# Attention A's last part: roots of the variances on GpSimd in halves, a second projection with the layer-norm weight in it, three weight pieces decoded ahead instead of four

## The chip, the cores and the metric

The kernel runs on the 8 cores of one Trainium2 chip. Two cores share one batch entry; there is no exchange between cores. A time is the device time of the slowest core in microseconds (us). In a core, five engines run their own queues in order and meet only at semaphores: TensorE (PE; its weight loads are PEld), VectorE (DVE), ScalarE (ACT), GpSimd (POOL) and SyncE (SP), which issues most DMAs. ScalarE can issue DMAs too.

## The reference

`x` is (4, 512, 256). Four blocks follow one another, each on a layer norm of the running `x`:

```
x = x + attn_a(layernorm(x))     # 16-wide tokens, two window branches of 8, convolution, projection
x = x + ffn(layernorm(x))        # gate, up, down with 4-bit weights that are decoded in the kernel
x = x + attn_b(layernorm(x))     # 16 heads, rotary, causal
x = x + ffn(layernorm(x))
```

The part that is changed is the end of `attn_a`:

```
att = concatenate([x1, x2], -1) @ proj_w + proj_b          # 16 values a token
mu, var = att.mean(-1), ((att - mu) ** 2).mean(-1)
normed = (att - mu) * rsqrt(var + 1e-5) * ln_w + ln_b
tok = tok + normed, then transposed (0, 2, 1) and reshaped
```

The feed-forward weights come as codes and scales; each value is a code's value times a scale.

## The kernel before

The program has four stages with a barrier of all engines after each: `prepare()` (attention A and the first part of the decoding), `feed_forward` (first), attention B, `feed_forward` (last, on half of the rows). Only the first two matter here.

**Attention A** holds 512 rows in four tiles of 128 rows (`X[:, j]`, `xna[:, j]`). VectorE takes the statistics of each tile (L714), GpSimd raises the four variances to the power -1/2 in one instruction of 128x4 (L514), VectorE normalises (L731), TensorE transposes (L596) and multiplies (L606, L615). Products, scores and softmax follow on VectorE with sums on TensorE (L647). ScalarE's queue begins with four loads (`shifted`, `conv`, `bd1`, `bd2`, L533 to L539), SyncE's with the four tiles of `x` (L464) and then constants, weights, codes and scales. VectorE waits for the first three loads of ScalarE before L723.

**The end of attention A.** VectorE subtracts its mean from the projection (`bdp`, and the bias row `pb_`; L763 to L766) and writes the bias out wide as `pb_wide`. TensorE puts the bias into banks 2 and 3 (L690) and adds the projection of the branches (`brt`, L697), so `att` comes with mean zero. For each half ScalarE squares `att` out of PSUM (L582) and copies it (L583); GpSimd multiplies the copy by `ln_w` (L526); VectorE sums the squares over 16 columns (L849) into `v16`, 64 columns in all. It then takes the root itself for all 64 columns, with a first guess from the bits (L853) and three rounds of three instructions (L856 to L858), multiplies (L864), and adds the normalised rows with `ln_b` (L867), which GpSimd had added to them (L521, after the last product of VectorE). Each tile is stored to `scratch` by SyncE in 64-byte pieces (L493), and loaded back in the other order into `a_back` (L498) once both stores of its half have landed. `add_attention(n)` adds it to half n of `X` (L446): half 0 at the end of `prepare`, half 1 at the start of the feed-forward stage.

**The weights** come in 12 pieces, `PIECES[n]` = (matrix, quarter), in the order gate, up, down of quarter 0, then of quarter 1, and so on. A piece takes on VectorE five instructions for the codes (`decode_codes`, L354 to L358) and one for the values (`decode_values`, L370), on ScalarE the f16 part (`weight_hi`, L389), on VectorE the remainder (`weight_lo`, L394). Two buffers `mag` and `wf` alternate. The first `EARLY` = 4 pieces are decoded in `prepare`, the other 8 in the feed-forward stage at the steps of `LATE_AT`.

**The first feed-forward stage** has 16 steps. In step i, TensorE multiplies gate and up (L979, 12 matmuls of 512 columns) and then `down(i - 2)` (L1005, 8 matmuls of 256 columns on `ih` and 4 on `il`), which needs the halves `ih` (ScalarE, L946) and `il` (VectorE, L1056) of `inter`. VectorE's step i is: codes and values of the piece in `LATE_AT` (if i is in it), remainder of the piece of step i - 1 (if there was one), `inter_lo(i - 1)` (L1056), and the product `inter(i)` (L1078).

## Time and profile before

| | |
|---|---|
| median of 2 runs (lowest, highest) | 277.93 us (277.39, 278.47) |
| the profiled execution, its own time | 276.98 us |
| span of its slowest core, core 6 | 275.2 us |
| spans of the 8 cores | 272.0 to 275.2 us |
| busy on core 6 (share of the span) | PE 225.2 us (82%), DVE 183.6 us (67%), ACT 97.8 us (36%), POOL 40.1 us (15%) |

The span runs from the first to the last instruction of a core; the time of the execution is 1.8 us longer. Engines overlap, so busy times don't add up; a share says nothing about which engine a stage waits for. On core 6, `prepare` runs from 0 to 85.1 us with its barrier, the first feed-forward stage to about 158.8 us. The clock of TensorE is granted in two levels; the page gives it as a share of full speed.

### The profile page before, as it was taken

The page shows a single profiled execution, that of the slowest core. Times are in us where ns is not written, and L with a number is a line of the kernel's source. Part 1 is how long each engine was busy: PE and PEld are TensorE (multiplying, and loading weights), DVE is VectorE, ACT ScalarE, POOL GpSimd, SP SyncE. Part 2 cuts the span into 40 slices and gives each one's busy share as a digit, 9 for nine tenths or more (in the row PEclk, how much of TensorE's full clock was granted, in tenths as well). Part 3 has the DMA queues.
Part 4 walks back from the last instruction along what each step waited for, and adds up shares of the span by engine and source line. Part 5 has one row for each costly group of instructions (what it writes and reads, how often), then busy time and mean ns, then how long its engine had stood idle before and what let it go on. Part 6 is the DMA issues. An engine that isn't in the chain of part 4 may idle for free. (4 is left out here: it accounts for less than half of the span.)

```text
span 275.2 us, 4131 instructions; the slowest of 8 cores (272.0 to 275.2 us)
## 1 busy us (share of the span) xinstructions
PE 225.2 (82%) x1556; PEld 157.7 (57%) x1556; DVE 183.6 (67%) x377; ACT 97.8 (36%) x161; POOL 40.1 (15%) x38
## 2 busy tenths in 40 slices
PE   8399999950006999999999859897999975899993
PEld 3179999930002746655666426352567763588883
DVE  1649999989967799999974658685245453242332
ACT  1055000240122453554644011554256681232230
POOL 1100000412002000000000041314337470100000
PEclk9969999996555899999999999998599999599999
DMA  3945930000913100000000000214200000000001
GB/s 94 244 135 145 235 135 0 0 0 8 99 45 142 53 0 4 0 0 2 0 1 2 0 5 9 79 27 116 33 0 3 3 3 0 1 2 0 2 0 38
DMA packets 17256, 11.46 MB, mean 42 GB/s; under 512 B 9554, under 2 KB 14802, under 8 KB 17234
## 3 DMA queue, kind: packets, MB, share of 16 engines
q1 hardware_dynamic: 16660, 10.88, 16.3%
q10 hardware_dynamic: 576, 0.32, 0.4%
q8 instruction: 12, 0.20, 0.3%
q14 instruction: 8, 0.07, 0.1%
HBM read 9.80 MB, written 1.38 MB: 41 GB/s over the span
## 5 line engine op out<-in xcount | busy, mean ns | idle before, releaser
L979 PE MATMUL banks<-row_memory,w_hi 128*128 128x256 f16 (+1 forms) x264 | 57.3, 329 | 0.0
L254 PE MATMUL banks<-w_hi 128*128 128x512 f16 x70 | 22.7, 473 | 30.4 <-PEq L882 25.3
L1005 PE MATMUL banks<-w_hi,arena 128*128 128x256 f16 x192 | 35.0, 273 | 0.1
L979 PEld LDWEIGHTS banks<-row_memory,w_hi 128*128 128x128 f16 x264 | 26.5, 100 | 14.4 <-ACT row_memory L932 0.9
L939 ACT ACTIVATE arena<-banks,c_ge 128x512 f32<-128x512 f32 x24 | 16.5, 686 | 45.0 <-PE banks L979 45.0
L979 PE MATMUL banks<-row_memory,w_lo 128*128 128x256 f16 (+1 forms) x132 | 32.4, 328 | 0.0
L1056 DVE TENSOR_TENSOR arena<-arena 128x512 f16<-128x512 f32 x24 | 16.6, 690 | 23.4 <-ACT arena L946 23.1
L254 PEld LDWEIGHTS banks<-w_hi 128*128 128x128 f16 x70 | 7.8, 117 | 40.7 <-issue 35.9
L647 PE MATMUL banks<-arena,con 128*128 128x128 f32 x208 | 25.0, 275 | 0.0
L1528 DVE TENSOR_REDUCE nmax<-banks 128x1 f32<-128x512 f32 (+1 forms) x32 | 16.3, 554 | 12.2 <-PE banks L1388 12.2
L647 PEld LDWEIGHTS banks<-arena,con 128*128 128x128 f32 x208 | 24.0, 192 | 0.0
L1258 POOL TENSOR_TENSOR arena<-arena 128x640 f16<-128x640 f32 (+1 forms) x16 | 21.1, 1332 | 19.4 <-ACT arena L1300 19.3
L1005 PE MATMUL banks<-w_lo,arena 128*128 128x256 f16 x96 | 22.4, 272 | 0.0
L389 ACT ACTIVATE w_hi<-wf 128x1024 f16<-128x1024 f32 x12 | 12.7, 1057 | 27.0 <-DVE wf L370 27.0
L1005 PEld LDWEIGHTS banks<-w_hi,arena 128*128 128x128 f16 x192 | 18.7, 98 | 4.8 <-ACT arena L946 0.7
L1078 DVE SCALAR_TENSOR_TENSOR arena<-arena,c_in,banks 128x512 f32<-128x512 f32 x24 | 17.8, 743 | 4.3 <-PE banks L979 4.3
L979 PEld LDWEIGHTS banks<-row_memory,w_lo 128*128 128x128 f16 x132 | 13.3, 101 | 8.3
L242 POOL TENSOR_TENSOR rstd<-veps,half_neg 128x2 f32<-128x2 f32 (+1 forms) x4 | 3.3, 829 | 100.6 <-DVE veps L235 100.6
L394 DVE TENSOR_TENSOR w_lo<-wf,w_hi 128x1024 f16<-128x1024 f32 x12 | 14.7, 1222 | 2.7 <-ACT w_hi L389 2.7
L946 ACT CAST arena<-arena 128x512 f16<-128x512 f32 x24 | 14.6, 609 | 3.5 <-DVE arena L1078 3.4
L370 DVE SCALAR_TENSOR_TENSOR wf<-mag,rpow,arena 128x1024 f32<-128x1024 f16 x12 | 15.4, 1284 | 0.4
L1293 ACT ACTIVATE arena<-banks 128x640 f32<-128x640 f32 x16 | 11.2, 700 | 10.5 <-PE banks L1414 10.5
(166 smaller groups left out, 357.9 us busy)
## 6 DMA issues: line engine op xcount, KB each, us to landing
arena<-in_b_qkv_t SPq DMA_DIRECT2D x1, 1280.0 KB, 6.6
arena<-in_gate_scale_t SPq DMA_DIRECT2D x4, 256.0 KB
arena<-in_up_scale_t SPq DMA_DIRECT2D x4, 256.0 KB
arena<-in_down_scale_t SPq DMA_DIRECT2D x4, 256.0 KB
con<-in_consts SPq DMA_DIRECT2D x1, 529.0 KB, 14.7
row_memory<-in_x SPq DMA_DIRECT2D x4, 128.0 KB, 5.3
row_memory<-in_x_rows SPq DMA_DIRECT2D x1, 512.0 KB, 14.3
scratch<-arena SPq DMA_DIRECT2D x4, 128.0 KB, 4.8
```

Of the source, the lines that this page charges most:

```text
L254: nc.tensor.matmul(o, w_hi[0][:, F - P:F], w_hi[0][:, F - ROWS:F], start=True, stop=True)
L370: nc.vector.scalar_tensor_tensor(wf[n % 2][:].rearrange("p (e n) -> p e n", e=2), mag[n % 2][:], rpow2[:, m:m + 1], g, ALU.mult, ALU.mult) ...
L394: nc.vector.tensor_tensor(piece_of(w_lo, n), values_of(n), piece_of(w_hi, n), ALU.subtract).then_inc(s["weight_lo_ready"], 1)
L647: ins = nc.tensor.matmul(o, ident, prod[br][:, x_, 2 * n:2 * n + 2].rearrange("p g b -> p (g b)"), start=x_ == 0, stop=stage < 2 and x_ == ...
L939: nc.scalar.activation(gl[i % 2], gate_bank(i), ACT.Gelu_apprx_tanh, scale=c_ge[:, 0:1]).then_inc(s["gelu_ready"], 1)
L946: nc.scalar.copy(ih[i % R], inter[i % R]).then_inc(s["inter_hi_ready"], 1)
L979: ins = nc.tensor.matmul(o[:, g * rows:(g + 1) * rows][:, cols], w[:, c:c + P], xx[:, kt, cols], start=n == 0, stop=n == 3 * KT - 1)
L1005: ins = nc.tensor.matmul(down_tile(j), v[i % R][:, g * rows + j * P:g * rows + (j + 1) * P], w[:, c:c + D], start=False, stop=end and v is ...
L1056: nc.vector.tensor_tensor(il[i % R], inter[i % R], ih[i % R], ALU.subtract).then_inc(s["inter_lo_ready"], 1)
L1078: nc.vector.scalar_tensor_tensor(inter[i % R], gl[i % 2], c_in[:, 0:1], up_bank(i), ALU.mult, ALU.mult).then_inc(s["inter_ready"], 1)
L1258: nc.gpsimd.tensor_tensor(pl[n % PR][:, mine], pt[n % PR][:, mine], ph[n % PR][:, mine], ALU.subtract).then_inc(s["b_plo_ready"], 1)
L1528: nc.vector.tensor_reduce(nmax[:, QT * n + t:QT * n + t + 1], bank(score_base(n), ring)[:, o:o + w], AX.X, ALU.max, negate=True).then_inc( ...
```

## The change: what it does

- ScalarE waits for the first tile of `x` before its four loads. The statistics and the roots of the four tiles are taken in two halves (two GpSimd instructions of 128x2 in place of one of 128x4).
- GpSimd adds `ln_b` to the normalised rows as soon as they are transposed, not after VectorE's last product.
- VectorE also makes `bdp_w` (`bdp` times `ln_w`) and a weighted wide bias `pb_wide_w`; TensorE puts the weighted bias into banks 0 and 1 and runs eight more matmuls, so that `att * ln_w` stands in PSUM. ScalarE's copy and GpSimd's multiplication by `ln_w` are gone.
- The root of `v16` is taken by GpSimd in two instructions of 128x32, in place of VectorE's ten. `decode_values(1)` now stands ahead of the wait for them.
- ScalarE issues the third and fourth store, ahead of `weight_hi(1)`.
- `EARLY` is 3: piece 3 moves to step 0 of the feed-forward stage, and `LATE_AT` has nine steps.

```diff
-EARLY = 4
+EARLY = 3
...
-        LATE_AT = dict(zip((0, 2, 4, 5, 7, 8, 10, 11), range(EARLY, len(PIECES))))
+        LATE_AT = dict(zip((0, 1, 3, 4, 5, 7, 8, 9, 11), range(EARLY, len(PIECES))))
...
-                    for j in range(RT):
+                    for j in range(QT):
                         dst = scratch[:, j * P * CH:(j + 1) * P * CH].rearrange("c (p w) -> p c w", w=CH)
                         sp.wait_ge(s["a_tok_ready"], j + 1)
...
-                    pool.wait_ge(s["a_product"], WG * 4)
                     xt3 = xna[:].rearrange("p j (t c) -> p (j t) c", c=CH)
...
+                    TH = RT * CH // 2
                     for m in range(2):
-                        pool.wait_ge(s["a_att_out"], m + 1)
-                        a3 = att[:, m * RT * D // 2:(m + 1) * RT * D // 2].rearrange("p (t c) -> p t c", c=CH)
-                        nc.gpsimd.tensor_tensor(a3, a3, lw.unsqueeze(1).broadcast_to([P, RT * CH // 2, CH]), ALU.mult
-                                                ).then_inc(s["a_weighted"], 1)
+                        h = slice(m * TH, (m + 1) * TH)
+                        pool.wait_ge(s["a_att_var"], m + 1)
+                        nc.gpsimd.tensor_tensor(r16[:, h], v16[:, h], half_neg[:, 0:1].broadcast_to([P, TH]), ALU.pow
+                                                ).then_inc(s["a_att_rstd"], 1)
...
+                    act.wait_ge(s["a_x_in0"], 16)
                     act.dma_start(shifted[:].rearrange("p a b c -> p (a b c)"), a_shifted_blocks
...
-                        nc.scalar.copy(att[:, h], bank(2 + m)).then_inc(s["a_att_out"], 1)
+                    t4 = tok.rearrange("p (j c w) -> p j c w", j=RT, c=CH)
+                    for j in range(QT, RT):
+                        act.wait_ge(s["a_tok_ready"], j + 1)
+                        act.dma_start(scratch[:, j * P * CH:(j + 1) * P * CH].rearrange("c (p w) -> p c w", w=CH), t4[:, j]
+                                      ).then_inc(s[f"a_stored{j // QT}"], 16)
                     for n in range(1, EARLY):
                         weight_hi(act, n)
...
+                    for m in range(2):
+                        nc.tensor.matmul(bank(m), ident, pb_wide_w, start=True, stop=False, skip_group_check=True)
                     pe.wait_ge(s["a_branch_t_out"], 1)
                     pe.wait_ge(s["a_second_t_out"], 1)
...
+                    for first, weights, ready in ((2, bdp, "a_proj_ready"), (0, bdp_w, "a_weighted_ready")):
+                        for j in range(RT):
...
+                        link(nc.vector.tensor_tensor(pb_w[:], pb_, lw, ALU.mult))
+                        nc.vector.tensor_tensor(bdp_w[:], bdp[:], lw.unsqueeze(1).broadcast_to([P, WIN, CH]), ALU.mult)
+                        for wide_, row in ((pb_wide[:], pb_), (pb_wide_w, pb_w[:])):
...
-                    link(nc.vector.tensor_scalar(r16[:].bitcast(i32), v16[:].bitcast(i32), -0.5, float(0x5F3759DF),
-                                                 ALU.mult, ALU.add))
-                    for _ in range(3):
-                        link(nc.vector.scalar_tensor_tensor(t16[:], r16[:], -0.5, r16[:], ALU.mult, ALU.mult))
-                        link(nc.vector.tensor_tensor(t16[:], t16[:], v16[:], ALU.mult))
-                        link(nc.vector.scalar_tensor_tensor(r16[:], t16[:], 1.5, r16[:], ALU.add, ALU.mult))
-
+                        link(nc.vector.tensor_reduce(v16[:, h], half_of(att2, m), AX.X, ALU.add))
+                        nc.vector.tensor_scalar(v16[:, h], v16[:, h], 1.0 / CH, EPS, ALU.mult, ALU.add
+                                                ).then_inc(s["a_att_var"], 1)
+
+                    decode_values(dve, 1)
                     dve.wait_ge(s["a_xn_biased"], 1)
                     for m in range(2):
                         h = slice(m * TH, (m + 1) * TH)
-                        dve.wait_ge(s["a_weighted"], m + 1)
-                        link(nc.vector.tensor_tensor(half_of(att, m), half_of(att, m),
+                        dve.wait_ge(s["a_weighted_ready"], m + 1)
+                        dve.wait_ge(s["a_att_rstd"], m + 1)
+                        link(nc.vector.tensor_tensor(half_of(att, m), bank(m).rearrange("p (t c) -> p t c", c=CH),
                                                      r16[:, h].unsqueeze(2).broadcast_to(full), ALU.mult))
...
-                    decode_values(dve, 1)
...
-                    decode_codes(dve, link, 3)
-                    decode_values(dve, 3)
-                    weight_lo(dve, 3)
```

VectorE's queue at the end of `prepare`, before: from the scaling of the variances (`v16`) to the adds that make the output tiles (`xna` in the input), then the values of piece 1 (`wf1`) and its remainder.

```order
L851 TENSOR_SCALAR v16<-v16 128x64
L853 TENSOR_SCALAR r16<-v16 128x64
L856 SCALAR_TENSOR_TENSOR t16<-r16 128x64
L857 TENSOR_TENSOR t16<-t16,v16 128x64
L858 SCALAR_TENSOR_TENSOR r16<-t16,r16 128x64
...
L864 TENSOR_TENSOR arena<-arena,r16 128x512
L867 TENSOR_TENSOR arena<-arena,xna 128x16x16 x2
L864 TENSOR_TENSOR arena<-arena,r16 128x512
L867 TENSOR_TENSOR arena<-arena,xna 128x16x16 x2
L370 SCALAR_TENSOR_TENSOR wf1<-mag1,rpow2,arena 128x1024
L394 TENSOR_TENSOR w_lo0<-wf0,w_hi0 128x2x512
L394 TENSOR_TENSOR w_lo1<-wf1,w_hi1 128x2x512
```

The same place now:

```order
L869 TENSOR_REDUCE v16<-arena 128x32
L870 TENSOR_SCALAR v16<-v16 128x32
L869 TENSOR_REDUCE v16<-arena 128x32
L870 TENSOR_SCALAR v16<-v16 128x32
L373 SCALAR_TENSOR_TENSOR wf1<-mag1,rpow2,arena 128x1024
L879 TENSOR_TENSOR arena<-banks,r16 128x512
L882 TENSOR_TENSOR arena<-arena,xna 128x16x16 x2
L879 TENSOR_TENSOR arena<-banks,r16 128x512
L882 TENSOR_TENSOR arena<-arena,xna 128x16x16 x2
L397 TENSOR_TENSOR w_lo0<-wf0,w_hi0 128x2x512
L397 TENSOR_TENSOR w_lo1<-wf1,w_hi1 128x2x512
```

The ten instructions of the root have left VectorE; the values of piece 1 (L373) stand where they were, ahead of L879, which waits for GpSimd.

ScalarE's queue at the same place now, from the f16 part of piece 0 to the end of the stage (`w_hi` are the f16 parts, `scratch` is in DRAM):

```order
L392 ACTIVATE w_hi<-wf 128x2x512
L588 ACTIVATE arena<-banks 128x512 x2
L592 DMA scratch<-arena 128x16x16 x2
L392 ACTIVATE w_hi<-wf 128x2x512
L392 ACTIVATE w_hi<-wf 128x2x2x256
```

The two stores stand between the squares and the f16 parts of pieces 1 and 2; the copies are gone, and so is a third f16 part.

VectorE's queue in the feed-forward stage now, steps 3 (its end), 4 and 5; a piece's codes are the first five rows of a step, L373 its values, L397 a remainder, L1067 the low half, L1089 the product:

```order
L373 SCALAR_TENSOR_TENSOR wf1<-mag1,rpow2,arena 128x1024
L1067 TENSOR_TENSOR arena<-arena 128x512
L1089 SCALAR_TENSOR_TENSOR arena<-arena,c_in,banks 128x512
...
L373 SCALAR_TENSOR_TENSOR wf0<-mag0,rpow2,arena 128x1024
L397 TENSOR_TENSOR w_lo2<-wf1,w_hi2 128x2x2x256
L1067 TENSOR_TENSOR arena<-arena 128x512
L1089 SCALAR_TENSOR_TENSOR arena<-arena,c_in,banks 128x512
...
L373 SCALAR_TENSOR_TENSOR wf1<-mag1,rpow2,arena 128x1024
L397 TENSOR_TENSOR w_lo0<-wf0,w_hi0 128x2x512
L1067 TENSOR_TENSOR arena<-arena 128x512
L1089 SCALAR_TENSOR_TENSOR arena<-arena,c_in,banks 128x512
```

Steps 4 and 5 hold a remainder and a new piece each, directly behind step 3 with a piece; the same comes again in steps 7 to 9. Before, no two steps with both stood in a row.

## Rows read from the trace of the kernel before

**Rows 1.** Timeline of VectorE, 0 to 14 us: start, us, engine, line, operation

```profile
3.51 0.43 DVE L714 BATCH_NORM_STATS2 a_stats<-row_memory 128x6 f32<-128x256 f32 x1 [2.37 <-DMA row_memory<-in_x]
...
9.79 0.49 DVE L723 TENSOR_TENSOR shifted<-shifted,conv 128x64 f32<-128x64 f32 x3
...
11.20 1.38 DVE L731 TENSOR_SCALAR xna<-row_memory,a_mv,a_rstd 128x256 f32<-128x256 f32 x4 [0.40 <-POOL a_rstd L514]
```

**Rows 2.** DMA issues of ScalarE's queue, to 100 us: last number is issue to landing

```profile
bd<-in_a_qkv_blocks ACTq DMA_DIRECT2D x2, 96.0 KB, 6.4
...
shifted<-in_a_shifted_blocks ACTq DMA_DIRECT2D x1, 96.0 KB, 2.9
```

**Rows 3.** Timeline of VectorE, 49 to 57 us

```profile
49.39 2.01 DVE L764 TENSOR_SCALAR centre<-centre 128x8 f32<-128x8 f32 x1
...
51.97 0.15 DVE L764 TENSOR_SCALAR centre<-centre 128x1 f32<-128x1 f32 x1
...
52.37 0.43 DVE L766 COPY pb_wide<-a_row 128x512 f32<-128x512 f32 x1
```

**Rows 4.** Timeline of GpSimd, whole span

```profile
10.04 1.13 POOL L514 TENSOR_TENSOR a_rstd<-a_veps,half_neg 128x4 f32<-128x4 f32 x1 [8.61 <-DVE a_veps L719]
48.13 3.24 POOL L521 TENSOR_TENSOR xna<-xna,a_row 128x1024 f32<-128x1024 f32 x1 [36.97 <-DVE arena L438]
...
159.44 1.01 POOL L242 TENSOR_TENSOR rstd<-veps,half_neg 128x4 f32<-128x4 f32 x1 [70.38 <-DVE veps L235]
...
233.99 0.69 POOL L242 TENSOR_TENSOR rstd<-veps,half_neg 128x2 f32<-128x2 f32 x1 [6.29 <-DVE veps L235]
```

**Rows 5.** Timeline of TensorE, 54 to 60 us

```profile
54.59 1.98 PE L690 MATMUL banks<-pb_wide,con 128*128 128x512 f32 x4
57.76 2.02 PE L697 MATMUL banks<-bdp,arena 128*128 128x128 f32 x16 [1.18 <-DVE arena L840]
```

**Rows 6.** Timeline of VectorE, 60 to 84 us

```profile
61.51 0.69 DVE L849 TENSOR_REDUCE v<-arena 128x32 f32<-128x512 f32 x1 [0.29 <-ACT arena L582]
...
67.57 0.67 DVE L864 TENSOR_TENSOR arena<-arena,r 128x512 f32<-128x512 f32 x1
...
70.32 2.44 DVE L394 TENSOR_TENSOR w_lo<-wf,w_hi 128x1024 f16<-128x1024 f32 x2
...
77.73 0.75 DVE L446 TENSOR_TENSOR row_memory<-row_memory,xna 128x256 f32<-128x256 f32 x2
...
82.31 1.23 DVE L394 TENSOR_TENSOR w_lo<-wf,w_hi 128x1024 f16<-128x1024 f32 x1 [1.12 <-ACT w_hi L389]
```

**Rows 7.** The four stores: issue time in ns (min/median/max), first and last start

```profile
L493 SPq DMA_DIRECT2D scratch<-arena x4: 380/924/1413, 67.3 to 69.9; - x4
```

**Rows 8.** Timeline of SyncE's queue: the four loads back

```profile
72.47 3.91 SPq L498 DMA_DIRECT2D xna<-scratch  x4
```

**Rows 9.** Timeline of all engines, 169.5 to 172 us (attention B)

```profile
169.98 1.15 POOL L1250 TENSOR_TENSOR arena<-arena 128x512 f16<-128x512 f32 x1 [7.31 <-ACT arena L1269]
170.00 1.41 DVE L1507 TENSOR_TENSOR arena<-arena 128x256 f32<-128x256 f32 x1
```

**Rows 10.** Timeline of VectorE, 92 to 118 us (first feed-forward stage)

```profile
94.98 0.74 DVE L1078 SCALAR_TENSOR_TENSOR arena<-arena,c_in,banks 128x512 f32<-128x512 f32 x1
...
108.92 0.22 DVE L354 TENSOR_SCALAR mag<-arena 128x128 int32<-128x128 int32 x1
...
111.63 1.22 DVE L394 TENSOR_TENSOR w_lo<-wf,w_hi 128x1024 f16<-128x1024 f32 x1
112.76 0.69 DVE L1056 TENSOR_TENSOR arena<-arena 128x512 f16<-128x512 f32 x1
...
114.02 1.22 DVE L394 TENSOR_TENSOR w_lo<-wf,w_hi 128x1024 f16<-128x1024 f32 x1
```

**Rows 11.** Timeline of TensorE: the second part of `down(3)` and of `down(4)`

```profile
112.22 0.60 PE L1005 MATMUL banks<-w_hi,arena 128*128 128x256 f16 x4
...
116.12 0.60 PE L1005 MATMUL banks<-w_hi,arena 128*128 128x256 f16 x4
```

More of the change, by code:

```diff
@@ L148, in program @@
         proj = sb("proj", [CH, CH])
+        bdp_w = sb("bdp_w", [P, WIN, CH])
         pb_wide = sb("pb_wide", [P, ROWS])
@@ L691, in _ @@
                                          skip_group_check=True)
+                    for m in range(2):
+                        nc.tensor.matmul(bank(m), ident, pb_wide_w, start=True, stop=False, skip_group_check=True)
                     pe.wait_ge(s["a_branch_t_out"], 1)
                     pe.wait_ge(s["a_second_t_out"], 1)
[L694 to L701 removed]
+                    for first, weights, ready in ((2, bdp, "a_proj_ready"), (0, bdp_w, "a_weighted_ready")):
+                        for j in range(RT):
+                            for h in range(HALVES):
+                                o = bank(first, 2)[:, (j * HALVES + h) * P:(j * HALVES + h + 1) * P]
+                                ins = nc.tensor.matmul(o, brt[:, h, j * P:(j + 1) * P],
+                                                       weights[:].rearrange("p a b -> p (a b)"), start=False,
+                                                       stop=j % 2 == 1 and h == HALVES - 1, skip_group_check=True)
+                            if j % 2:
+                                ins.then_inc(s[ready], 1)
                 @block.vector
```

57 lines of the change are left out of this document (27 added, 30 removed).

## Prediction

> **What bounds the kernel now.** I read the page first, then the timeline of VectorE, then the other engines where it waits. The chain of waits on the page covers only the last stage, and says nothing of the two that change. In `prepare` VectorE is the bound: from its first product to the end it hardly rests, and its last remainder ends at 83.54 [rows 6]; the barrier follows. What comes off VectorE's path there shortens the stage, so long as nothing else takes its place. SyncE is not late: its last load back is issued by 76.4 [rows 8], and the first add of loaded rows, 77.73, waits for nothing [rows 6]. In the first feed-forward stage TensorE is the bound: the second parts of `down(3)` and `down(4)` start at 112.22 and 116.12 [rows 11], a step of 3.90 us, and it waits for nobody. VectorE is close behind: a step with a piece and a remainder runs from 108.92 to 114.02, 5.10 us [rows 10].
>
> **The change part by part.** The sum is made against the profiled execution, 276.98 us, which is 0.95 under the median of the runs.
>
> *Start.* Statistics of tile 0 start at 3.51; the taps of the weights at 9.79, and the normalisation at 11.20 after the root, 0.40 late [rows 1]. ScalarE's loads now start at about 3.5, so `bd1`, third of four, at 4.5 and not at 1.7. VectorE waits for it ahead of L723, and L731 stands behind that. From issue to landing `bd` took 6.4, `shifted` 2.9 [rows 2]: it lands between 7.4 and 10.9. L723 to L726 ran from 9.79 to the root's wait, 1.0 in all, so L731 starts at 8.7 at the earliest (tiles 2 and 3 would then have come right behind tile 1) and at 11.9 at the latest. Against 11.20 that is -2.5 to +0.7. Less traffic beside the loads speaks for the lower half: I take -0.5.
>
> *`ln_b` early.* VectorE's scalar operation on 8 columns took 2.01 us and ended at 51.40, where GpSimd's add (48.13, 3.24 us) ends [rows 3, 4]: it waited for it. The same line takes 0.15 on one column [rows 3]. GpSimd's add now runs behind the transposes that follow L731, while VectorE waits for ScalarE's copies before its first product. Gain 1.86.
>
> *Weighted projection on VectorE.* A multiply of 16 columns, one of 128 and one more wide copy. The copy of 512 columns takes 0.43 and one column 0.15 [rows 3], so the three take between 0.7 and 1.3; I take 0.8, as the multiplies are near the short end. VectorE reaches the copies of the branch 1.0 earlier and ends them at 56.6, not at 57.6.
>
> *On TensorE.* The bias took 1.98 for two banks [rows 5]; four banks take 4.0, from 54.6 to 58.5. The projection, which started at 57.76 after waiting 1.18 for VectorE, now starts at 58.5: TensorE's cover of 1.18 is gone and its own bias is what is late. Its first half is ready at 59.5, its second at 60.5, the weighted ones by 62.5, ahead of their reader. ScalarE's squares, without the copies between them, end at 60.2 and 61.2, and VectorE's sums (0.69 each) at 60.9 and 62.0, each with 0.2 for the scaling. Before, the second sum ended at 62.20 [rows 6]. So none of the gain up to here reaches the roots.
>
> *The roots.* VectorE's ten instructions and the first half's output took from 62.20 to 67.57 [rows 6]. Nothing in the trace takes a power of 32 columns. Two columns take 0.69, four take 1.01 [rows 4], both with nothing beside them: 0.16 a column, on 0.37. Straight on, 32 columns take 5.4. The lower bound is that further columns are free: 1.0. I take 5.4, since columns three and four cost as much as one and two do over an instruction's fixed part. The first power then runs from 61.2 to 66.6, the second to 72.0. VectorE has the values of piece 1 (1.2) to do meanwhile and then waits; the second half takes 1.7 as before (0.67 [rows 6] and two adds), and ends at 73.7, 4.4 later than before.
>
> *Behind it.* The first remainder ends at 74.9. ScalarE's two stores take 0.4 and 0.9 [rows 7], the second from 73.7, and only then comes the f16 part of piece 1 (1.1, as VectorE's wait of 1.12 for a later one shows [rows 6]; to 75.7): VectorE waits 0.9 for it, and both remainders are done at 76.9. From there to the end of the add L446 it took 5.8 before (72.7 to 78.48 [rows 6]), so `prepare` ends at 82.7. Before, piece 3 stood behind it to 83.54. So the whole tail gains 0.8: the 5.1 us of piece 3 pay for the 4.4 of the powers, and the piece is not saved, only moved. Queues behind the waits: the stores of tiles 1 and 2 go out from 67.7 on, their loads back from about 72.5, so the add at 81.9 finds its rows; ScalarE's stores are in by 79, their loads back by 82, ahead of the next stage's add.
>
> *Piece 3 in the feed-forward stage.* VectorE's product of step 0 ends at 95.72 [rows 10]. A step with piece and remainder takes 5.10; without the remainder (1.13, from 111.63 to 112.76 [rows 10]) 3.97; without the piece (2.71, from 108.92 to 111.63) 2.39. The new steps end: 1 at 100.8, 2 at 103.2, 3 at 107.2, 4 at 112.3. The low half of step 4 stands in step 5 behind piece and remainder and is ready 2.71 + 1.13 + 0.60 later, at 116.7. TensorE wants it at 116.12 [rows 11]: it waits 0.6. Steps 5 to 8 end at 117.4, 119.8, 123.7, 128.8; the low half of step 8 is ready at 133.3, wanted at 116.12 + 4 x 3.90 + 0.6 = 132.3: 1.0 more. Behind that VectorE's steps are short again. Cost 1.6, with 0 (it fits after all) and 3.9 (all of the piece, 2.71 + 1.13) as bounds.
>
> *Sum.* -0.5 - 0.8 + 1.6 = +0.3: 277.3 for the profiled execution, 278.2 as a median.
>
> **Rivals.**
>
> *A. The powers shut VectorE out.* GpSimd's multiply of 1.15 us, started at 169.98, stretched VectorE's two-input operation of 170.00 to 1.41, until 171.41 [rows 9]; the add of 48.13 did the same to a scalar operation. If a power of 32 columns holds VectorE off for its whole length, the scaling of the second half waits to 66.6, the second power starts behind the values of piece 1, 68.2 to 73.6, and the adds L867 of the first half wait for its end; the second half ends at 76.2 instead of 73.7. That is +2.5, +3.2 if the second power gets ahead of the values: 280.7 to 281.4, slower than before. It decides if VectorE's operations of this kind are held for over 1 us in all. Against it: VectorE's L723 to L726 ran beside the power of 10.04 (1.13, against 1.01 alone) and were done at 10.79 without a stretch [rows 1, 4]; but that power had four columns to read, and 32 may not be read ahead. The Trainium skill, in SBUF — State Buffer, section Who interferes with whom, says that a VectorE instruction with two SBUF inputs contends with a GpSimd instruction that reads SBUF, and that the loser waits for the whole instruction. The rows of attention B agree, the row of the small power does not.
>
> *B. The power is cheap.* At 1.0 us for 32 columns both are done at 63.4; VectorE goes from the values straight on, and the second half ends at 66.9, 6.8 before my case; what follows needs the loads back of tiles 1 and 2 at 73.8, ahead of its add. 271.4; at 2.4 us a power, 272.2. For it: GpSimd's plain operations cost 2.5 ns a column (3.24 us for 1024 with a wait in it), and a loop over more columns may run better than over four. The Trainium skill, in GPSIMD Engine Reference, section 3.1, has about 2.6 cycles an element for a two-input operation; an estimate by that puts a power of 32 columns near 0.5 us, and the time at about 271. The step from 0.69 to 1.01 for two columns is some sixty times that, so I don't follow it here.
>
> *C. The start gives more.* `bd1` lands at 7.4, and the normalisation starts 2.5 earlier. For it: the loads before it then have the queues to themselves. 276.2. Against it: they come behind the whole of SyncE's traffic of that time.
>
> **Chances.** My case 0.42 (277 to 280); A 0.20; B 0.22; C 0.16. Two per cent of the median, 5.5 us, is what a measurement of this kernel tells from no change: limits 272.4 and 283.5. Under 272.4 ends about two thirds of B and a little of the overlap of B and C: 0.16. Over 283.5 only A with a late `bd1` and a dearer piece 3: 0.06. The rest, 0.78, is within. The range is 271.5 to 282.3: it takes in A with the bounds of start and piece, and B down to its better half.
>
> **What would show it.** The duration of L531 (the new power): 5.4 is my case, 1 to 2.5 is B. VectorE's scaling L870 and values L373 at their usual 0.2 and 1.3, or stretched (A). VectorE waiting some 3 to 4 us for GpSimd at each L879. The bias matmuls as long as 4.0 and no wait of L710 for VectorE. ScalarE's f16 part of piece 1 behind the stores, with VectorE waiting for it. In the feed-forward stage two waits of TensorE for L1067, 0.6 and 1.0. L734 and what follows waiting for `bd` at the start, or not. I am wrong if the power's price isn't linear, or if the loads of ScalarE land much sooner or later.

## The result

| | before | after |
|---|---|---|
| median (lowest, highest) | 277.65 us (276.54, 300.47), 30 runs | 279.32 us (278.3, 296.97), 31 runs |
| ratio to before, 95% interval | | 1.0056 [1.0041, 1.007] |
| profiled execution, its own time | 276.98 us | 280.05 us |
| span of the slowest core | 275.2 us (core 6) | 278.3 us (core 2) |

The ratio leaves out executions in which one group of four cores ran at a lower clock; so do all ratios below. By it the change costs 1.6 us: within 2%, but slower beyond its own uncertainty. Forecast were 278.2 us, so 0.3 more than before.

The page of the kernel after, its head, the rows of sections 1 and 2 and one group of section 5 (busy us, share of the span, number; then the granted clock in tenths, by fortieths of the span; then busy time, mean ns | idle time before them):

```profile
span 278.3 us, 4166 instructions; the slowest of 8 cores (272.6 to 278.3 us)
PE 232.3 (83%) x1576; PEld 161.0 (58%) x1576; DVE 179.6 (65%) x372; ACT 97.2 (35%) x159; POOL 47.8 (17%) x39
PEclk9959999996555899999999997999579996599998
L1016 PE MATMUL banks<-w_hi,arena 128*128 128x256 f16 x192 | 35.1, 273 | 1.4 <-DVE arena L1067 1.3
```

VectorE has lost 4.0 us of work, from 183.6 to 179.6, GpSimd has gained 7.7, and the time has not fallen. The last row is new: TensorE waits 1.3 us for the low halves.

**By stage.** A core's landmarks tell more than its busy times. Means over the eight cores, in us (from the first row of each landmark in each core's timeline; the last stage begins with the statistics of its layer norm):

| | before | after | difference | forecast |
|---|---|---|---|---|
| normalisation of the first tile starts | 11.08 | 10.82 | -0.3 | -0.5 |
| last add of the attention's output ends | 68.43 | 72.29 | +3.9 | +3.9 |
| first feed-forward stage starts | 84.04 | 83.73 | -0.3 | -1.3 |
| first feed-forward stage lasts | 73.36 | 74.99 | +1.6 | +1.6 |
| attention B lasts | 74.73 | 76.34 | +1.6 | 0 |
| the last stage lasts | 41.48 | 40.40 | -1.1 | 0 |

These are one execution of each kernel, and two executions of the same code differ. `prepare` is the same in the changed kernel and in that of experiment 5 below, and there the normalisation starts at 10.39, the output ends at 71.53 and the next stage starts at 83.03 in the mean: 0.4, 0.8 and 0.7 earlier. A part of this is TensorE's granted clock at its first products (L616 and L625): they take 6.3 us on a core whose clock stays at 1.00 and 7.7 to 9.3 where it is at half speed for a part of them. One core of eight kept the full clock in the changed kernel, three in experiment 5, none in the kernel before. A difference of some tenths in this table is therefore not the change's alone.

VectorE of the kernel after, at the end of `prepare` (core 2; start, us, and in brackets the idle time before a row and what ended it), to be read against [rows 6]:

```profile
62.09 0.18 DVE L870 TENSOR_SCALAR v<-v 128x32 f32<-128x32 f32 x1
62.18 1.28 DVE L373 SCALAR_TENSOR_TENSOR wf<-mag,rpow,arena 128x1024 f32<-128x1024 f16 x1
67.01 0.69 DVE L879 TENSOR_TENSOR arena<-banks,r 128x512 f32<-128x512 f32 x1 [3.56 <-POOL r L531]
67.74 1.02 DVE L882 TENSOR_TENSOR arena<-arena,xna 128x256 f32<-128x256 f32 x2
72.37 0.69 DVE L879 TENSOR_TENSOR arena<-banks,r 128x512 f32<-128x512 f32 x1 [3.61 <-POOL r L531]
...
77.77 1.23 DVE L397 TENSOR_TENSOR w_lo<-wf,w_hi 128x1024 f16<-128x1024 f32 x1 [2.60 <-ACT w_hi L392]
...
83.97 0.75 DVE L449 TENSOR_TENSOR row_memory<-row_memory,xna 128x256 f32<-128x256 f32 x2
```

GpSimd at the same place, and in the next fence ScalarE (ACTq is its issuing of DMAs):

```profile
61.45 10.81 POOL L531 TENSOR_TENSOR r<-v,half_neg 128x32 f32<-128x32 f32 x2 [45.47 <-DVE v L870]
```

```profile
73.72 2.92 ACTq L592 DMA_DIRECT2D scratch<-arena  x2
76.68 1.06 ACT L392 ACTIVATE w_hi<-wf 128x1024 f16<-128x1024 f32 x1 [15.35 <-issue]
```

Two powers take 10.81 us, and VectorE waits 3.56 and 3.61 for them: 7.2 us idle, while work that needs no root (remainders, codes and values of piece 2) stands behind the second wait. The next idle time is 2.60, for ScalarE, which issues stores for 2.92 us ahead of a cast that VectorE needs. So three holes of 9.8 us in all stand in the row of a stage from which the change took 8.6 us of VectorE's time (3.5 for the roots, 5.1 for a piece with its wait).

### The profile page after: what moved, and what is told of

The parts are those of the page before. It is cut to its first block and busy times, and to the rows that moved or that the text cites. A ratio compares the mean times of both kernels' runs of the same rounds, so it can differ in the third digit from the quotient of the medians.

```text
span 278.3 us, 4166 instructions; the slowest of 8 cores (272.6 to 278.3 us)
## 1 busy us (share of the span) xinstructions
PE 232.3 (83%) x1576; PEld 161.0 (58%) x1576; DVE 179.6 (65%) x372; ACT 97.2 (35%) x159; POOL 47.8 (17%) x39
## 5 line engine op out<-in xcount | busy, mean ns | idle before, releaser
L990 PE MATMUL banks<-row_memory,w_hi 128*128 128x256 f16 (+1 forms) x264 | 55.9, 321 | 0.0
L255 PE MATMUL banks<-w_hi 128*128 128x512 f16 x70 | 25.4, 518 | 27.7 <-PEq L893 23.5
L1016 PE MATMUL banks<-w_hi,arena 128*128 128x256 f16 x192 | 35.1, 273 | 1.4 <-DVE arena L1067 1.3
L990 PEld LDWEIGHTS banks<-row_memory,w_hi 128*128 128x128 f16 x264 | 25.8, 98 | 14.0 <-ACT row_memory L943 0.9
L990 PE MATMUL banks<-row_memory,w_lo 128*128 128x256 f16 (+1 forms) x132 | 31.6, 321 | 0.0
L255 PEld LDWEIGHTS banks<-w_hi 128*128 128x128 f16 x70 | 8.4, 125 | 39.8 <-issue 36.0
L1067 DVE TENSOR_TENSOR arena<-arena 128x512 f16<-128x512 f32 x24 | 16.5, 688 | 22.0 <-ACT arena L957 22.0
L392 ACT ACTIVATE w_hi<-wf 128x1024 f16<-128x1024 f32 x12 | 12.7, 1057 | 39.7 <-DVE wf L373 24.4
L1539 DVE TENSOR_REDUCE nmax<-banks 128x1 f32<-128x512 f32 (+1 forms) x32 | 16.3, 553 | 12.3 <-PE banks L1399 12.3
L1016 PEld LDWEIGHTS banks<-w_hi,arena 128*128 128x128 f16 x192 | 18.5, 98 | 6.6 <-DVE arena L1067 2.3
L1016 PE MATMUL banks<-w_lo,arena 128*128 128x256 f16 x96 | 22.4, 273 | 0.0
L1089 DVE SCALAR_TENSOR_TENSOR arena<-arena,c_in,banks 128x512 f32<-128x512 f32 x24 | 17.8, 741 | 2.4 <-PE banks L990 2.4
L531 POOL TENSOR_TENSOR r<-v,half_neg 128x32 f32<-128x32 f32 x2 | 10.8, 5422 | 45.5 <-DVE v L870 45.5
L397 DVE TENSOR_TENSOR w_lo<-wf,w_hi 128x1024 f16<-128x1024 f32 x12 | 14.6, 1218 | 3.7 <-ACT w_hi L392 3.7
L373 DVE SCALAR_TENSOR_TENSOR wf<-mag,rpow,arena 128x1024 f32<-128x1024 f16 x12 | 15.4, 1283 | 0.4
```

Source lines behind the costliest of these rows:

```text
L255: nc.tensor.matmul(o, w_hi[0][:, F - P:F], w_hi[0][:, F - ROWS:F], start=True, stop=True)
L373: nc.vector.scalar_tensor_tensor(wf[n % 2][:].rearrange("p (e n) -> p e n", e=2), mag[n % 2][:], rpow2[:, m:m + 1], g, ALU.mult, ALU.mult) ...
L397: nc.vector.tensor_tensor(piece_of(w_lo, n), values_of(n), piece_of(w_hi, n), ALU.subtract).then_inc(s["weight_lo_ready"], 1)
L990: ins = nc.tensor.matmul(o[:, g * rows:(g + 1) * rows][:, cols], w[:, c:c + P], xx[:, kt, cols], start=n == 0, stop=n == 3 * KT - 1)
L1016: ins = nc.tensor.matmul(down_tile(j), v[i % R][:, g * rows + j * P:g * rows + (j + 1) * P], w[:, c:c + D], start=False, stop=end and v is ...
L1067: nc.vector.tensor_tensor(il[i % R], inter[i % R], ih[i % R], ALU.subtract).then_inc(s["inter_lo_ready"], 1)
```

## The experiments

Each kernel is the changed one with one edit, unless said otherwise. "Against the change" is the difference of the two ratios to before, times 277.65 us. Means are over the eight cores of one profiled execution. They show where time goes; how much it is in all is taken from the ratio, as the two differ by 1 to 2 us at the end (in experiment 1 the mean end is 6.8 earlier and the ratio says 4.9). The names in the changed kernel stand some lines further on than before: L879 is L864 of before, L882 is L867, L397 is L394, L449 is L446, L1016 is L1005, L1067 is L1056.

**1. The root back on VectorE**, ten instructions on all 64 columns in place of GpSimd's two.

```diff
-                        nc.gpsimd.tensor_tensor(r16[:, h], v16[:, h], half_neg[:, 0:1].broadcast_to([P, TH]), ALU.pow
+                    link(nc.vector.tensor_scalar(r16[:, 0:2 * TH].bitcast(i32), v16[:, 0:2 * TH].bitcast(i32), -0.5, float(0x5F3759DF),
+                                                 ALU.mult, ALU.add))
+                    for k in range(3):
...
```

> The changed kernel with one thing undone: the root of the 64 columns is taken by VectorE again (ten instructions, 3.7 us in the trace before), behind the scaling and ahead of the values of piece 1. Theory 1, the powers are what the tail pays for: with two powers of 5.4 us the output tiles end at 74.1; with 3.7 us on VectorE and the values of piece 1 behind it they end near 70.6, so VectorE's two waits of 3.6 us for GpSimd are gone, the first feed-forward stage starts about 3.5 us earlier, and the time is near 275.8. Rival, the stores and the loads back are what the end of the stage waits for, and the powers only fill that wait: then the stage ends as now, with VectorE waiting ahead of its add of loaded rows, and the time stays at 279.3.

Measured: 273.6 us, ratio 0.9881 [0.9842, 0.992], 4.9 us against the change. The output ends at 66.60 in the mean, 5.7 earlier than in the changed kernel, and all of it reaches the next stage (77.93 for 83.73). Of the 5.7, 1.0 lies ahead of the root, where nothing was edited (the second sum of squares ends at 59.20 for 60.24); the other 4.7 are the edit's, and the ratio says 4.9. VectorE's timeline of this kernel (core 0), the root's first and last row and the wait that is left:

```profile
61.81 0.20 DVE L869 TENSOR_SCALAR r<-v 128x64 int32<-128x64 int32 x1
...
64.18 0.22 DVE L874 SCALAR_TENSOR_TENSOR r<-t,r 128x64 f32<-128x64 f32 x1
...
72.00 1.23 DVE L397 TENSOR_TENSOR w_lo<-wf,w_hi 128x1024 f16<-128x1024 f32 x1 [1.99 <-ACT w_hi L392]
```

The ten instructions take 2.6 us. In the kernel before they had taken 3.5, from 62.47 to 65.94 (the 3.7 of the expectation has the scaling in it), and the row that differs is the first (timelines of VectorE and of GpSimd, kernel before, core 6):

```profile
62.47 1.13 DVE L853 TENSOR_SCALAR r<-v 128x64 int32<-128x64 int32 x1
```

```profile
61.06 2.49 POOL L526 TENSOR_TENSOR arena<-arena,a_row 128x512 f32<-128x512 f32 x2 [9.69 <-ACT arena L583]
```

GpSimd's multiplication by `ln_w` ended at 63.55 and VectorE's operation at 63.60; on all eight cores the operation took 1.13 or 1.14 before and 0.20 here. With that multiplication gone, the root on VectorE became 0.9 us cheaper: the gain above what was expected (4.9 for 3.5) comes from here, in part. The weighted projection was thus worth something, and the power on GpSimd gave it away.

**2. Piece 3 back in `prepare`** (`EARLY` 4, the old table).

```diff
-EARLY = 3
+EARLY = 4
-        LATE_AT = dict(zip((0, 1, 3, 4, 5, 7, 8, 9, 11), range(EARLY, len(PIECES))))
+        LATE_AT = dict(zip((0, 2, 4, 5, 7, 8, 10, 11), range(EARLY, len(PIECES))))
+                    decode_codes(dve, link, 3)
+                    decode_values(dve, 3)
+                    weight_lo(dve, 3)
```

> The changed kernel with one thing undone: four pieces are decoded in the first stage, and the eight others stand at their old steps. Theory 1, piece 3 costs 1.3 us of TensorE's waiting in the feed-forward stage and 5.1 us in the first stage: TensorE's two waits for the low halves are gone, the first stage is 5.1 us longer, and the time is 3.8 us longer, 283.1. Rival, the piece fits into waits of VectorE at the end of the first stage (the loads back are late there anyway): then the time falls by the 1.3 us, to 278.0.

Measured: 281.3 us, ratio 1.0159 [1.0127, 1.019], 2.9 us more than the change. The next stage starts at 88.14 in the mean, 4.4 later, and lasts 72.93, 2.1 less; TensorE waits for nobody there; attention B is 1.5 shorter. The piece costs 4.4 us in `prepare`, and 2.1 in the feed-forward stage with up to 1.5 more in attention B. Moving it is the part of the change that pays, 2.9 us by the ratio (3.8 were expected), and it pays for more than half of what the powers cost (4.9, experiment 1).

**3. ScalarE's loads without the wait for the first tile.**

```diff
-                    act.wait_ge(s["a_x_in0"], 16)
```

> The changed kernel with one thing undone: ScalarE issues its four loads at once and doesn't wait for the first tile of x; the roots stay in halves. Theory 1, the wait moves the delay from the tiles to the weights and gains little: the normalisation starts near 11.1 on the mean of the cores in place of 10.8, and the time is 0 to 0.5 us longer. Rival, the wait costs, since the last weight tile lands at 10.8 on the slowest core: without it the slowest core's normalisation starts near 10.6 and the time is 1 us shorter, 278.3.

Measured: 278.63 us, ratio 1.0056 [1.0035, 1.0077], the same as the change. The normalisation starts at 10.30 in the mean; in seven profiled kernels with the wait in place it starts at 10.32 to 10.82. Neither the wait nor its absence is seen in the time: "rows loaded first" brings nothing as the queue of VectorE stands.

**4. All four stores from SyncE**, as before.

```diff
-                    for j in range(QT):
+                    for j in range(RT):
...
-                        act.dma_start(scratch[:, j * P * CH:(j + 1) * P * CH].rearrange("c (p w) -> p c w", w=CH), t4[:, j]
...
```

> The changed kernel with one thing undone: SyncE issues all four stores again, and ScalarE goes straight on to the f16 parts of pieces 1 and 2. Theory 1, ScalarE's stores hold up the f16 part of piece 1, for which VectorE waits 2.6 us: that wait is gone, the stage ends 2.5 us earlier, and the time is near 276.8. Rival, SyncE then issues the loads back of the first half behind the stores of the second, some 3 us later, and VectorE waits for them ahead of its add: the gain is lost, and the time is 279 or more.

Measured: 277.01 us, ratio 1.0006 [0.9978, 1.0034], 1.4 us against the change. VectorE's wait for ScalarE is gone, both remainders run in one piece. Timelines of VectorE and of SyncE's queue (core 6):

```profile
74.73 2.35 DVE L397 TENSOR_TENSOR w_lo<-wf,w_hi 128x1024 f16<-128x1024 f32 x2
```

```profile
69.13 6.71 SPq L496 DMA_DIRECT2D scratch<-arena  x4
75.89 4.26 SPq L501 DMA_DIRECT2D xna<-scratch  x4
```

In the profiled execution the next stage starts 2.3 earlier in the mean (81.47), which is about the wait (2.60 on core 2, 2.1 in the mean of the eight cores); by the ratio it is 1.4, give or take 0.9. SyncE issues its last load back by 80.15 and is not late: L449 runs at 82.04. So the direct way, 6.71 us for four stores in one queue, costs nothing here, and the way over ScalarE costs what stands behind it.

**5. The table spread out**: pieces at steps 6, 8, 9, 10, 12 in place of 5, 7, 8, 9, 11.

```diff
-        LATE_AT = dict(zip((0, 1, 3, 4, 5, 7, 8, 9, 11), range(EARLY, len(PIECES))))
+        LATE_AT = dict(zip((0, 1, 3, 4, 6, 8, 9, 10, 12), range(EARLY, len(PIECES))))
```

> The changed kernel with the nine late pieces at steps 0, 1, 3, 4, 6, 8, 9, 10, 12 in place of 0, 1, 3, 4, 5, 7, 8, 9, 11. Theory 1, TensorE's two waits (0.5 and 0.8 us in the trace of the changed kernel) come from three steps with a piece in a row: with the pieces set apart VectorE's low halves of steps 4 and 8 are ready in time, both waits are gone, the feed-forward stage lasts 73.7 in place of 75.0 us on the mean of the cores, and the time is 1.3 us shorter, 0.5% under the changed kernel. Rival, the stage has no room for a ninth piece at all, and the wait only moves to a later step: the stage stays at 75.0.

Measured: 276.98 us, ratio 0.9986 [0.9956, 1.0016], 1.9 us against the change. TensorE waits for nobody, the stage lasts 73.15 in place of 74.99. Attention B is 1.9 shorter too and the last stage 1.2 longer, so there is more in it than the 1.3 expected. The waits it takes away (timeline of TensorE and then the list of waits of TensorE, 92 to 155 us, both of the changed kernel, core 2):

```profile
117.78 0.61 PE L1016 MATMUL banks<-w_hi,arena 128*128 128x256 f16 x4 [0.51 <-DVE arena L1067]
```

```profile
PE banks L1016 <- DVE arena L1067: 1.3, 2, 0.8
```

**6. Work that needs no root put into the waits**: the f16 parts of pieces 1 and 2 ahead of ScalarE's stores, the remainder of piece 0 and the codes of piece 2 into the first wait, the remainder of piece 1 and the values of piece 2 into the second.

```diff
+                    weight_hi(act, 1)
+                    weight_hi(act, 2)
...
+                        if m == 0:
+                            weight_lo(dve, 0)
+                            decode_codes(dve, link, 2)
+                        else:
+                            weight_lo(dve, 1)
+                            decode_values(dve, 2)
                         dve.wait_ge(s["a_weighted_ready"], m + 1)
```

> The changed kernel, powers kept on GpSimd, but with other work put where VectorE waits for them: the remainder of piece 0 and the codes of piece 2 ahead of the first output half, the remainder of piece 1 and the values of piece 2 ahead of the second; ScalarE makes the f16 parts of pieces 1 and 2 ahead of its stores. Theory 1, the powers cost by the queue order alone: the work (2.7 and 2.4 us) fits into the two waits of 3.6 us, the output is ready no later (74.1 on core 2), VectorE ends the stage near 76, and the end is then set by SyncE's last load back near 81, so the feed-forward stage starts some 3 us earlier: 276.3. Rival (the port between VectorE and GpSimd): a power of 32 columns holds up VectorE's operations on codes, the output comes later by some 2 us and the gain is 1 us or less; the five operations on codes then last longer than 0.2 to 0.4 us each.

Measured: 277.44 us, ratio 0.9997 [0.9965, 1.0029], 1.6 us against the change. VectorE (core 4):

```profile
64.44 0.29 DVE L360 TENSOR_SCALAR mag<-mag 128x256 int32<-128x256 int32 x1
...
71.44 0.69 DVE L885 TENSOR_TENSOR arena<-banks,r 128x512 f32<-128x512 f32 x1 [1.39 <-POOL r L531]
...
77.61 0.76 DVE L449 TENSOR_TENSOR row_memory<-row_memory,xna 128x256 f32<-128x256 f32 x2 [3.37 <-DMA xna<-scratch]
81.76 0.75 DVE L1053 BATCH_NORM_STATS2 stats<-row_memory 128x6 f32<-128x256 f32 x2 [3.39 <-PEq L895]
```

SyncE's queue there:

```profile
72.17 7.81 SPq L501 DMA_DIRECT2D xna<-scratch  x4
```

This is the run that shows what the powers are. The holes are filled (1.00 and 1.39 left of 3.56 and 3.61), VectorE has finished its decoding by 74.2, and the next stage starts at 80.83 in the mean, 2.9 earlier, as theory 1 had it; by the ratio 1.6 are left, as the stages behind last longer (the last one by 0.8). The rival's sign is missing: the codes take 0.22 to 0.42 beside the power, as elsewhere. But it is half of the 5.8 by which taking the powers away moved that stage (experiment 1), because the output (last add to 73.2) is stored, and has to be loaded back, at the same time as ever. L449 waits 3.37 for the rows, and the barrier takes 3.39 more, for SyncE, whose last loads wait for ScalarE's stores and are issued by 79.98. The powers stand on the path through `scratch`, not on VectorE's work alone; filling the waits can't take them off it.

**7. Three edits together**: the root on VectorE (1), the f16 part of piece 1 ahead of ScalarE's stores, the table of 5.

> The changed kernel with three edits: the root back on VectorE, ScalarE's f16 part of piece 1 ahead of its two stores, and the nine late pieces at steps 0, 1, 3, 4, 6, 8, 9, 10, 12. The root alone gave 0.9881 of the kernel before. Theory 1, the three are independent: the f16 part takes away VectorE's wait of 2.0 us (1.4 of it in time, as with SyncE's stores), the table 1.3 us: 2.7 us less than with the root alone, a ratio of 0.978, near 271. Rival, with VectorE ahead of it the end of the stage is set by the loads back: the f16 part gives nothing more, and the ratio is 0.983.

Measured: 271.07 us, ratio 0.9756 [0.9707, 0.9805], 8.3 us against the change. VectorE has no wait for ScalarE left between the two first remainders, and 0.20 us for the rows (core 4):

```profile
68.12 2.33 DVE L397 TENSOR_TENSOR w_lo<-wf,w_hi 128x1024 f16<-128x1024 f32 x2
...
75.71 0.76 DVE L449 TENSOR_TENSOR row_memory<-row_memory,xna 128x256 f32<-128x256 f32 x2 [0.20 <-DMA xna<-scratch]
```

4.9 for the root (experiment 1), 1.9 for the table (5) and 1.4 for the stores (4) are 8.2: the gains add up.

**8. The normalisation ahead of the taps**: L748 stands before L739, where VectorE waits for `bd1`.

```diff
+                    for j in range(RT):
+                        if j % QT == 0:
+                            dve.wait_ge(s["a_rstd_ready"], j // QT + 1)
+                        nc.vector.tensor_scalar(xna[:, j, :], X[:, j, :], a_mv[:, j, 0:1],
...
                     dve.wait_ge(s["a_first_weights_in"], 16 * 3)
```

> The changed kernel with VectorE's normalisation of the four tiles ahead of the taps (the first weights' wait stands behind it). Theory 1, the early tiles gain nothing because VectorE's queue has the wait for bd1 ahead of the normalisation (3.6 us on core 2, until 10.76, with the roots done at 7.97): the normalisation now starts near 8.0, the transposes follow as soon as the constants are there, and the first product is 1.5 to 2.5 us earlier: the time is near 277.3. Rival, the weights themselves are what the first multiplication waits for, and with the taps behind them it can't start before 12: the gain is under 1 us. A second thing to see is TensorE's granted clock at 12 to 20 us: a shorter rest of TensorE may leave it at full.

Measured: 277.92 us, ratio 1.0021 [0.9991, 1.005], 1.0 us against the change. The normalisation starts 4.2 earlier in the mean (6.64), but TensorE's first product, L616, only 2.5 on core 4 (13.16 for 15.69). VectorE there:

```profile
9.98 0.50 DVE L746 TENSOR_TENSOR shifted<-shifted,conv 128x64 f32<-128x64 f32 x3 [1.50 <-DMA bd<-in_a_qkv_blocks]
10.51 2.34 DVE L748 TENSOR_TENSOR bd<-shifted 128x64 f32<-128x64 f32 x1
12.88 0.22 DVE L749 TENSOR_TENSOR bd<-bd,shifted 128x64 f32<-128x64 f32 x1
```

GpSimd there:

```profile
10.43 2.34 POOL L525 TENSOR_TENSOR xna<-xna,a_row 128x1024 f32<-128x1024 f32 x1 [2.72 <-DMA bd<-in_a_qkv_blocks]
```

An add of 64 columns takes 2.34 us in place of 0.22: it starts behind GpSimd's add and ends at 12.85, when that has ended at 12.77. All eight cores show it: on four an add of the first blocks is held, for 2.25 to 2.37 us, on the other four the taps of the second (2.67 in place of 0.49). The granted clock, which the expectation asks for, was 0.50 on core 4 from 12 to 16 us and 0.53 in the changed kernel; from 8 to 20 us it stayed at 1.00 on two cores of eight, for one in the changed kernel.

**9. The same, with GpSimd's add held back** until the second blocks are made.

```diff
                     pool.wait_ge(s["attn_a_weights_in"], 16 * 5)
+                    pool.wait_ge(s["second_blocks_ready"], 1)
```

> The changed kernel with the normalisation ahead of the taps (as in the run before it), and GpSimd's add of ln_b held back until VectorE has made the second blocks. Theory (GpSimd's plain add of 2.34 us held VectorE's two-input tap operations for its whole length, 10.51 to 12.85): they now take 0.5 us together, TensorE's first product L616 starts at 11.1 and not at 13.16, and 2.0 us of it reach the end: ratio to before 0.995 (276 us). Rival (the wait was for the load of bd, or the products behind are set by something else): ratio 1.002, as without the hold.

Measured: 276.61 us, ratio 0.9947 [0.9914, 0.998], 2.0 us less than in 8, as its theory had it in number. VectorE and TensorE (core 4):

```profile
10.00 0.23 DVE L749 TENSOR_TENSOR bd<-shifted 128x64 f32<-128x64 f32 x1
```

```profile
10.54 3.72 PE L617 MATMUL banks<-bd,arena 128*128 128x256 f32 x16 [1.64 <-DVE bd L750]
```

The first product starts at 10.54, where it started at 13.16 in 8 and at 15.69 in the changed kernel, on the same core. But the same sixteen products took 3.72 us here and 6.31 in 8, for TensorE's clock differs too. TensorE in 8, then stretches of 4 us of both (busy us and number on PE, PEld, DVE, ACT, POOL, then the granted clock as a share of 2.4 GHz), 8 first, both on core 4:

```profile
13.16 6.31 PE L616 MATMUL banks<-bd,arena 128*128 128x256 f32 x16 [4.19 <-DVE bd L749]
```

```profile
12.00:16.00 4.00, 2.84 (x7) 2.31 (x8) 1.71 (x7) 0.59 (x1) 0.77 (x1) 0.50 0.57 185
16.00:20.00 4.00, 4.00 (x16) 3.37 (x15) 3.22 (x6) 1.66 (x3) 0.00 (x0) 0.70 0.52 198
```

```profile
12.00:16.00 4.00, 4.00 (x23) 3.74 (x22) 3.67 (x5) 3.08 (x6) 1.42 (x1) 1.00 0.53 176
16.00:20.00 4.00, 4.00 (x27) 3.55 (x26) 4.00 (x8) 2.10 (x5) 0.00 (x0) 1.00 0.53 199
```

So the overlap alone is not shown to be worth the 2.0. In the mean over the cores the first product starts 1.2 earlier than in 8 (10.74 for 11.98) and the two groups of products end 2.8 earlier (17.25 for 20.04). Seven cores of eight kept the full clock here, two in 8, and the output ends 2.0 earlier (69.00 for 70.99). The hold and the clock come together, and no run parts them. Nor is the overlap gone, it has moved: GpSimd's add now runs beside VectorE's first products L441, one of which took 2.68 in place of 0.69 (core 5).

**10. All that helped**: 7 and 9 in one kernel.

> All that helped, in one kernel: root on VectorE, f16 part of piece 1 ahead of the stores, pieces spread to steps 6, 8, 9, 10, 12, normalisation ahead of the taps, and GpSimd's add held back behind the second blocks. Sum of the parts: 0.9756 (the three first), less 1.0 us for the order and 2.0 us for the hold: ratio 0.965 (267.8 us), if the start's gain is kept through the whole stage. Rival: the loads back at the end of the first stage are the bound there, and the gain of the start moves them as well, but the decoding of pieces 0 to 2 becomes late: ratio 0.972 to 0.976.

Measured: 266.78 us, ratio 0.9613 [0.9576, 0.965]: 10.7 us faster than before, 12.3 faster than the change, and a microsecond more than the sum of the parts (8.3 and 3.0), which the intervals allow for. In the mean the output ends at 64.78 and the next stage starts at 74.47, 9.6 earlier than before. The rows come back 0.50 us late (VectorE, core 4):

```profile
72.63 0.76 DVE L449 TENSOR_TENSOR row_memory<-row_memory,xna 128x256 f32<-128x256 f32 x2 [0.50 <-DMA xna<-scratch]
```

## Why the prediction was right where it was, and wrong where it was not

**The roots: right.** Linear in the columns, 5.4 us each; measured 10.81 for two, and VectorE's waits of 3.56 and 3.61 are the "3 to 4 us at each L879". Predicted starts were 61.2 and 66.6, measured 61.45 and 66.9 (half of 10.81 further on). Rival B, a cheap power, has fallen. The Trainium skill's rate in GPSIMD Engine Reference, section 3.1, is measured there on an add; the 5.4 us here for a power of 32 columns are some ten times the 0.5 us of the estimate by that rate, and it was right to follow the two short rows [rows 4] and not the rate.

**Rival A: fallen for the power, true for the add.** Beside powers that ran from 61.45 to 72.26, VectorE's scaling took 0.18, the values 1.28, the adds L882 1.02 for two, and in experiment 6 the codes 0.22 to 0.42: the durations that they have alone. Beside GpSimd's plain add a two-input operation took 2.34 for 0.22 (experiment 8), and moving that overlap gave 2.0 us, TensorE's clock included (experiment 9). So the rule that the Trainium skill gives in SBUF — State Buffer, section Who interferes with whom (two SBUF inputs against a GpSimd instruction that reads SBUF, the loser waits to the end), agrees with the add's rows and not with the power's; there the measurement decides. Why the power leaves VectorE alone no run here shows; that it reads little for its time (some 157 ns a column, from 0.69 us for two and 5.4 for 32) is a guess.

**TensorE's bias eats the gain of the early `ln_b`: right in the main.** The two groups of bias matmuls took 1.98 and 1.88 without a wait between them, and the projection started behind them, 3.5 us after the first (4.0 in the step). In the mean the second sum of squares ends 1.1 earlier than before (60.24 for 61.34), where the step and the start together had 0.7. "The output ends 3.9 later" was met to a tenth, which is luck: the profile of experiment 5 has 3.1. The timeline of TensorE (core 2; `score` holds the weighted wide bias):

```profile
55.21 1.98 PE L700 MATMUL banks<-pb_wide,con 128*128 128x512 f32 x4
57.03 1.88 PE L703 MATMUL banks<-score,con 128*128 128x512 f32 x4
58.75 1.95 PE L710 MATMUL banks<-bdp,arena 128*128 128x128 f32 x16
```

**The stores: the place right, the size wrong.** The step said: "ScalarE's two stores take 0.4 and 0.9", 1.3 in all, so VectorE waits 0.9. The view that answers to [rows 7], of the kernel after (ns, min/median/max):

```profile
L592 ACTq DMA_DIRECT2D scratch<-arena x2: 391/1439/2487, 73.7 to 74.2; - x2
```

The first took 391 ns as forecast, the second 2487 and not 900. The 0.9 was the median of [rows 7], whose largest is 1413; not even that would have held. VectorE waited 2.60. Over the eight cores the second store took 1.62 to 2.49 us and the wait was 2.1 in the mean, 1.2 above the 0.9. This is the term that missed: from the end of the output to the start of the next stage the forecast had 5.2 us less than before, and it was 4.2. Experiment 4 takes away the whole of the wait and gets 1.4, give or take 0.9.

**The start: small, for another reason.** Taken were -0.5, measured -0.3, and -0.6 in the mean of the seven profiled kernels with this start. VectorE waits 3.56 us for `bd1` ahead of the taps, as the step had it. That nothing of it would be left in the time (experiment 3), I had not said. What the order of VectorE's queue and the place of GpSimd's add are worth here, with TensorE's clock, is the 3.0 us of experiments 8 and 9, which neither kernel has. Rival C, a gain at the start by earlier data, has fallen.

**The feed-forward stage: right.** Two waits for L1067, at `down(4)` and `down(8)`, 0.51 and 0.80 on core 2, 1.3 in all for 1.6 forecast. The stage lasts 1.6 longer; the other 0.3 stays open.

**Attention B: not foreseen.** It lasts 1.6 longer and the last stage 1.1 less, 0.5 in sum. The forecast had both as unchanged. Stretches of 4 us near its start, core 6 of the kernel before and core 2 of the kernel after (busy us and number on PE, PEld, DVE, ACT, POOL, then the granted clock as a share of 2.4 GHz):

```profile
162.00:166.00 4.00, 3.00 (x15) 1.33 (x16) 2.75 (x6) 1.07 (x2) 0.62 (x2) 1.00 0.00 0
166.00:170.00 4.00, 4.00 (x31) 2.93 (x31) 2.98 (x5) 0.62 (x1) 0.02 (x1) 1.00 0.00 0
```

```profile
162.00:166.00 4.00, 2.21 (x12) 0.95 (x10) 2.88 (x4) 0.00 (x0) 3.19 (x3) 1.00 0.03 8
166.00:170.00 4.00, 3.54 (x12) 1.27 (x12) 1.40 (x3) 1.07 (x2) 0.00 (x0) 0.64 0.00 0
170.00:174.00 4.00, 4.00 (x31) 2.82 (x30) 3.00 (x6) 0.62 (x1) 0.04 (x1) 0.94 0.02 4
```

Here TensorE works for some 3.4 us at half clock (worked out from 0.64 and 0.94 in two stretches of 4 us), behind the layer norm between the stages, in which it does little. Seven of the eight cores have that stretch after, one before. With it the stage lasts 75.3 and 75.4 on two cores, without it 74.0; before, 75.8 with it and 74.5 to 74.7 without. On the other five cores it lasts 77.2, and these have a second difference: the clock falls for the last time some 6 to 7 us before the end of attention B, and on the other three cores just behind it (on core 0 the granted clock from 228 to 232 us is 1.00 and attention B ends at 232.09; on core 2 it is 0.50 from 232 to 236 us and attention B ends at 238.61). So the last stage takes over less of that half-clock time and lasts 39.6 to 39.7 where it lasts 41.6 to 41.7 on the three. Over the twelve profiled kernels (96 cores), attention B lasted 77.1 to 77.2 us on 20 cores and at most 75.8 on the other 76; all 20 are among the 26 whose feed-forward stage lasted 75.0 us or more, and on them the last stage is mostly 2 us shorter. So a longer feed-forward stage goes with more of attention B at the lower clock, and the last stage gives back what its end took. What decides is not settled: on the six other cores with 75.0 or more, attention B lasted 75.4 to 75.5.

**The sum.** -0.3 at the start of the next stage, +1.6, +0.5: +1.8 in the mean over the cores, by the ratio +1.6. The forecast +0.3 lacks 1.0 behind the output, where the stores are, and 0.5 from attention B and the last stage. The range held, and the time did not leave the 2% about the kernel before, as the chances had it. That the sign came out right is in part luck: +0.3 is what is left of terms of -1.3 and +1.6, and two profiles of the same code differ by more.

## What to carry to other kernels

An operation is not free because its engine is idle: look at who waits for it, and price it by its element count on that engine before moving it. Here 2.6 us on VectorE became 10.8 on GpSimd, on the path through a transposition in DRAM, and filling the waits gave back a third of what that cost (1.6 of 4.9 us). Look also for operations of two engines that hold each other up: GpSimd's multiplication cost the root 0.9 us, and a wait that moved GpSimd's add away from the first blocks gave 2.0 at the start, together with a better clock of TensorE. When a gain comes in front of matmuls, read the granted clock on both sides before you credit it. And put what others wait for in front of an engine's DMA issues.

## What the runs showed of the hardware that was not expected

- GpSimd's power costs 5.4 us for 128x32, close to the line through 0.69 us for two columns and 1.01 for four (5.5). VectorE's ten instructions for 128x64 take 2.6 us with GpSimd at rest.
- Issuing a store of 128x16x16 in 64-byte pieces took 0.39 us on ScalarE for the first and 1.62 to 2.49 for the second, directly behind it (eight cores); four of them one behind the other on SyncE took up to 6.71 us from first to last, with waits for the tiles in it.
- A two-input operation of VectorE on 64 columns took 2.34 us beside a GpSimd add of 2.34, and a one-input operation on 64 columns 1.13 beside a multiplication. Operations of both kinds kept their durations beside a power. In experiment 9 the loss went the other way on core 1: GpSimd's add of 2.35 us took 9.40 there, beside VectorE's products.
- A feed-forward stage that lasted 75.0 us or more, and not 72.9 to 74.9, went with some 2 us more in the following attention stage on 20 cores of 26.
- TensorE's first products (L616, L625) took 6.3 us on cores whose granted clock stayed at 1.00 from 12 to 20 us, and 7.7 to 9.3 in the changed kernel on those where it did not.
